# Routing and scatter of the first mixture moved into the latent attention, one region of rows per expert

### What is the reference?

```python
def _moe(h, gate_w, w1, w2):
    B, S, D = h.shape
    t = h.reshape(B * S, D)                      # 4608 tokens of 256
    logits = t @ gate_w
    top_v, top_i = jax.lax.top_k(logits, TOP_K)  # TOP_K = 2 of 8
    gates = jax.nn.softmax(top_v, axis=-1)
    combine = jnp.zeros((T, N_EXP), t.dtype).at[jnp.arange(T)[:, None], top_i].add(gates)
    hid = jax.nn.silu(jnp.einsum('td,edh->teh', t, w1))
    ye = jnp.einsum('teh,ehd->ted', hid, w2)
    out = jnp.einsum('te,ted->td', combine, ye)
x = x + _mla(_rmsnorm(x, g1), Wq, Wdkv, Wuk, Wuv, Wo)
x = x + _moe(_rmsnorm(x, g2), gate_w, w1, w2)
```

### Which lines change?

Each expert gets a region of 4608 rows in `xs`, so the slot of a token depends on its expert and on how many tokens chose that expert before it. With that the picking, counting and scatter of image b-1 are done during image b of the latent attention, and those of the last image in the block after it. The chunks read `xs` at a row that SP loads to a register, and the slots for the later gather are shifted back to the packed order of `ys`. `xs` grows from 12800 to 40960 rows; SP issues its zero stores, now 64, spread over the images of the attention. The POOL program of the latent attention is unrolled over the images. The first mixture's logits of all tokens are no longer kept.

```diff
@@ attention: sync
+            sp.wait_ge(zero_done, 1)
+            xs = keep["xs"].rearrange("(n p) d -> p n d", p=128)
+            some = 5
+            parts = xs.shape[1] // some
+            for i in range(parts):
+                sp.wait_ge(k_low.sem, i * KE * B // parts + 1)
+                sp.dma_start(xs[:, some * i:some * i + some], zero[:, :, :].to_broadcast([128, some, D])).then_inc(xs_zeroed, 16)
+            sp.wait_ge(xs_zeroed, 16 * parts)
@@ attention: scalar
-            act.wait_ge(zero_done, 1)
-            xs = keep["xs"].rearrange("(n p) d -> n p d", p=128)
-            for i in range(0, xs.shape[0], 5):
-                act.dma_start(xs[i:i + 5].rearrange("n p d -> p n d"), zero[:, :, :].to_broadcast([128, 5, D])).then_inc(xs_zeroed, 16)
             act.wait_ge(v_zeroed, 4)
...
-            act.wait_ge(xs_zeroed, 16 * (xs.shape[0] // 5))
@@ latent attention
-    W_AT, O_AT, T_AT, G_AT = 18, 19, 22, 23
+    P_AT, N_AT, W_AT, O_AT, T_AT, G_AT = 10, 16, 18, 19, 22, 23
...
+        order += [("n", 0)] if hd == N_AT else []
@@ latent attention: gpsimd
-            with pool.Fori(0, B) as b:
+            for b in range(B):
                 prepare(at_turn(b))
+                if b:
+                    pool.wait_ge(picked.sem, picked.now(b, 1))
+                    arrive.pool_mask(pool, ch)
+                    pool.sem_inc(chosen.sem, 1)
+                    pool.wait_ge(placed.sem, placed.now(b, 1))
+                    if b > 1:
+                        pool.wait_ge(scattered.sem, scattered.now(b - 1, 0))
+                    arrive.pool_slots(pool, ch, b - 1).then_inc(slotted.sem, 1)
+                    pool.wait_ge(slotted.sem, slotted.now(b, 0))
+                    pool.wait_ge(rows_done.sem, rows_done.now(b - 1, 1))
+                    arrive.pool_scatter(pool, rows, keep["xs"], b - 1, scattered.sem)
                 rms2.pool_inverse(pool, mean_sq2[:, :], sq2_done, rms_eps, minus_half, at_now(b))
@@ latent attention: tensor
+            def places(pe, b):
+                pe.wait_ge(chosen.sem, chosen.now(b, 0))
+                u = at_use("n", 0)
+                ring.claim(pe, b, u)
+                arrive.pe_places(pe, ring.bank(u)).then_inc(counted.sem, 1)
@@ latent attention: vector
-                    O_AT: add, T_AT - 1: routed_rows, G_AT: logits_copy}
+                    P_AT: pick_first, P_AT + 2: pick_second, N_AT: places, O_AT: add, T_AT - 1: routed_rows, G_AT: logits_copy}
@@
+class Arrivals:
+    NE = 8
...
+    def dve_pick(self, dve, ch, src, top, to):
+        ch.link(dve.tensor_reduce(top, src[:, :, :], AX.X, ALU.max))
+        ch.link(dve.tensor_tensor(self.pick[:, :, :], src[:, :, :], self.wide(top), ALU.is_ge))
+        ch.link(dve.tensor_tensor(self.pick[:, :, :], self.pick[:, :, :], self.each(self.rank[:, :]), ALU.mult))
+        ch.link(dve.tensor_reduce(self.best[:, :], self.pick[:, :, :], AX.X, ALU.max))
+        ch.link(dve.tensor_tensor(to[:, :, :], self.pick[:, :, :], self.wide(self.best[:, :]), ALU.is_equal))
...
+    def pool_mask(self, pool, ch):
+        ch.link(pool.tensor_tensor(self.mask[:, :, :], self.first[:, :, :], self.second[:, :, :], ALU.add))
+        ch.link(pool.tensor_tensor(self.until[:, 0], self.until[:, NJ], self.zero[:, :], ALU.add))
+        for j in range(NJ):
+            ch.link(pool.tensor_tensor(self.until[:, j + 1], self.until[:, j], self.mask[:, j], ALU.add))
+
+    def pe_places(self, pe, bank):
+        n = NJ * self.NE
+        pe.matmul(bank[0:TR, 0:n], self.tri[:, :], self.mask[:, :, :], start=True, stop=False)
+        return pe.matmul(bank[0:TR, 0:n], self.ones[0:TR, 0:TR], self.until[:, 0:NJ], start=False, stop=True)
+
+    def pool_slots(self, pool, ch, b):
+        for i, chosen in enumerate((self.first, self.second)):
+            ch.link(pool.tensor_tensor(self.sums[:, :, :], self.place[:, :, :], chosen[:, :, :], ALU.mult))
+            n = self.NE
+            while n > 2:
+                n //= 2
+                ch.link(pool.tensor_tensor(self.sums[:, :, 0:n], self.sums[:, :, 0:n], self.sums[:, :, n:2 * n], ALU.add))
+            ch.link(pool.tensor_tensor(self.slot_f[:, i].unsqueeze(2), self.sums[:, :, 0:1], self.sums[:, :, 1:2], ALU.add))
...
+    def pool_scatter(self, pool, rows, dram, b, done):
+        for j in range(NJ):
+            for i in range(2):
+                pool.indirect_dma_start(dram, bass.IndirectOffsetOnAxis(ap=self.slot_now[:, i, j:j + 1], axis=0),
+                                        rows[:, NJ * b + j], None).then_inc(done, 16)
@@ first mixture
-                pool_scatter(pool, rt.slot, rows, xs, SLOTS0 - 1, scattered, (slots_done, 1))
+                pool.wait_ge(picked, 1)
+                arrive.pool_mask(pool, ch)
+                pool.sem_inc(chosen, 1)
+                pool.wait_ge(placed, 1)
+                arrive.pool_slots(pool, ch, B - 1).then_inc(slots_done, 1)
+                pool.wait_ge(slots_done, 1)
+                arrive.pool_scatter(pool, rows, xs, B - 1, scattered)
+                pool.wait_ge(scattered, 16 * 2 * NJ)
...
-                ex.sp_program(sp, lambda b, i: chunk_rows(xs, b, 2, i, R),
+                def chunk(b, i):
+                    row = sp.value_load(x_row[0:1, bass.ds(b * 2 + i, 1)], min_val=0, max_val=SLOTS0 - N)
+                    return xs[bass.ds(row, N)].rearrange("(j p) d -> p j d", p=R)
```

More of the change, by code:

```diff
@@ L888, in _ @@
                 sp.dma_start(h[:, i * n:(i + 1) * n], h0[:, i * n:(i + 1) * n]).then_inc(h_in[i], 16)
+            sp.wait_ge(zero_done, 1)
+            xs = keep["xs"].rearrange("(n p) d -> p n d", p=128)
+            some = 5
+            parts = xs.shape[1] // some
+            assert parts * some == xs.shape[1]
+            for i in range(parts):
+                sp.wait_ge(k_low.sem, i * KE * B // parts + 1)
+                sp.dma_start(xs[:, some * i:some * i + some], zero[:, :, :].to_broadcast([128, some, D])).then_inc(xs_zeroed, 16)
+            sp.wait_ge(xs_zeroed, 16 * parts)
         @block.gpsimd
@@ L1164, in stage_latent @@
 def stage_latent(nc, A, keep, sem, sb, pb):
-    h, rows, ident, logits = keep["h"], keep["rows"], keep["ident"], keep["logits0"]
+    h, rows, ident, arrive = keep["h"], keep["rows"], keep["ident"], keep["arrive"]
     NH, HD, HP = 16, 16, 32
@@ L1244, in stage_latent @@
     logits_done = Tally(sem("logits_done"), 1, 1)
+    chosen, counted, placed = Tally(sem("chosen"), 1, 1), Tally(sem("lcounted"), 1), Tally(sem("placed"), 1)
+    picked, slotted = Tally(sem("picked"), 1), Tally(sem("slotted"), 1, 2)
+    arr_pool, scattered = sem("arr_pool"), Tally(sem("arr_scattered"), 16 * 2 * NJ)
+    picks = LoopChain(None, sem("picks"), 11)
     r_t_high, r_t_done = Tally(sem("r_t_high"), KD, KD), Tally(sem("r_t_done"), KD, KD)
@@ L1248, in stage_latent @@
                "s": lambda hd, i: (heads.exp_done, NJ * hd + 2 + i), "o": lambda i: (x1_done, 2 + i),
-               "t": lambda k: (t_t_done, k + 1), "g": lambda _: (logits_done, 1), "c": lambda _: (c_done, 2),
+               "t": lambda k: (t_t_done, k + 1), "g": lambda _: (logits_done, 1), "n": lambda _: (placed, 1), "c": lambda _: (c_done, 2),
                "r": lambda k: (r_t_done, k + 1), "w": lambda k: (o_t_done, k + 1),
@@ L1271, in stage_latent @@
     rms2 = Power(sem, sb, "rms2", ahead=0)
+    arr_consts = sem("arr_consts")
     w_in, consts, padded = sem("lat_w_in"), sem("lat_consts"), sem("padded")
@@ L1308, in prepare @@
                 rms1.pool_inverse(pool, mean_sq[:, :], sq_done, rms_eps, minus_half, at)
+            arrive.pool_consts(pool, arr_consts, pool_seen)
+            pool.wait_ge(arr_consts, 8)
+            pool.sem_inc(chosen.sem, chosen.ahead)
+            pool.sem_inc(slotted.sem, slotted.ahead)
+            ch = Chain(pool, arr_pool)
             prepare(at_first)
-            with pool.Fori(0, B) as b:
+            for b in range(B):
                 prepare(at_turn(b))
+                if b:
[9 more added lines that the diff above has]
+                    arrive.pool_scatter(pool, rows, keep["xs"], b - 1, scattered.sem)
                 rms2.pool_inverse(pool, mean_sq2[:, :], sq2_done, rms_eps, minus_half, at_now(b))
@@ L1320, in _ @@
                 pool.tensor_tensor(rows[:, slot(b)], t_rows[:, :, :], zero[:, :, :], ALU.add).then_inc(rows_done.sem, 1)
+            pool.wait_ge(scattered.sem, scattered.now(B - 1, 0))
         @block.scalar
@@ L1519, in _ @@
                 late[hd] = turn_z(g)
+            late[N_AT] = places
             late[W_AT] = turn_o
@@ L1619, in logits_copy, with pick_first, pick_second, places @@
                 dve.wait_ge(gated.sem, gated.now(b, 1))
-                dve.tensor_copy(logits[:, slot(b)], ring.bank(at_use("g", 0))[0:TR, 0:NJ * NE].rearrange("p (j e) -> p j e", e=NE))\
+                dve.tensor_copy(arrive.logits[:, :, :], ring.bank(at_use("g", 0))[0:TR, 0:NJ * NE].rearrange("p (j e) -> p j e", e=NE))\
                    .then_inc(logits_done.sem, 1)
```

(141 more changed lines are left out.)

5 lines of the change are left out of this document (1 added, 4 removed).

### Where does the old version spend its time?

The page is one execution under the profiler, slowest core; times in us unless marked ns, Lnnn a source line. Parts: engine busy times, 40 slices in busy tenths (PEclk is TensorE's granted clock), DMA queues, the critical chain, the costliest instruction groups (busy, mean ns, idle before and its releaser), DMA issues. The chain is left out here.

```text
span 4431.2 us, 85489 instructions
## 1 busy us (share of the span) xinstructions
PE 3587.9 (81%) x26274; PEld 3179.7 (72%) x26274; DVE 2800.0 (63%) x6520; ACT 2261.4 (51%) x5774; POOL 1244.0 (28%) x1630
## 2 busy tenths in 40 slices
PE   0099999999999969999999914996664149999989
PEld 0088988988988857777777713995443049899989
DVE  8377777777777756666666622664444864566556
ACT  0188888888878835555555502663221013344433
POOL 0044444444434401111110154223553034000034
PEclk9999999999999979999999956997776569999999
DMA  3822222222222200000000014652000011233333
GB/s 83 240 55 59 59 58 55 58 59 59 57 55 59 59 14 0 0 0 0 0 0 0 0 53 130 196 191 69 27 28 15 0 43 46 89 116 120 109 98 95
DMA packets 166608, 271.35 MB, mean 61 GB/s; under 512 B 28451, under 2 KB 101700, under 8 KB 165522
## 3 DMA queue, kind: packets, MB, share of 16 engines
q0 software_dynamic: 77088, 168.92, 14.6%
q1 hardware_dynamic: 74450, 88.04, 6.6%
q10 hardware_dynamic: 15008, 13.65, 0.9%
HBM read 124.04 MB, written 65.80 MB: 43 GB/s over the span
## 5 line engine op out<-in xcount | busy, mean ns | idle before, releaser
L618 ACT ACTIVATE lat_prob<-lring,lat_neg_max 96x96 f32<-96x96 f32 (+2 forms) x795 | 275.5, 413 | 378.8 <-DVE lat_neg_max L651 378.8
L477 POOL TENSOR_SCALAR attn_prob<-attn_prob,attn_inv_sum 96x288 f32<-96x288 f32 x259 | 259.0, 1000 | 736.5 <-DVE attn_inv_sum L496 736.4
L446 ACT ACTIVATE attn_prob<-ring,attn_neg_max 96x288 f32<-96x288 f32 x777 | 374.7, 488 | 118.6 <-DVE attn_neg_max L490 117.0
L651 DVE TENSOR_REDUCE lat_neg_max<-lring 96x1 f32<-96x96 f32 (+2 forms) x795 | 235.2, 347 | 170.5 <-PE lring L574 166.3
L490 DVE TENSOR_REDUCE attn_neg_max<-ring 96x1 f32<-96x288 f32 x777 | 306.1, 445 | 10.1 <-PE ring L404 4.7
L907 POOL DMA_DIRECT2D k_t<-k_of_pair x524 | 275.5, 537 | 111.0 <-DVE k_of_pair L1095 77.4
L591 PE MATMUL lat_p_o<-lat_prob_t,lv 96*32 96x288 f32 (+2 forms) x1578 | 305.8, 330 | 0.0
L404 PE MATMUL ring<-k_t,q_t 128*96 128x288 f32 x1554 | 273.6, 310 | 5.0 <-DVE q_t L1095 2.2
L119 DVE TENSOR_TENSOR attn_prob_t<-attn_p_t,attn_prob_t 96x864 fp32r<-96x864 f32 x257 | 268.3, 1044 | 0.0
L573 PE MATMUL lring<-lk_t,lq_t 128*96 128x96 f32 (+2 forms) x1590 | 265.1, 291 | 3.2 <-ACT t_t L1336 2.5
L417 PE MATMUL attn_p_t<-ident,attn_prob 96*96 96x96 f32 x2322 | 240.4, 249 | 31.4 <-DVE attn_prob_t L119 25.8
(11 more groups left out here) (421 smaller groups left out, 11576.7 us busy)
## 6 DMA issues: line engine op xcount, KB each, us to landing
k_t<-k_of_pair POOLq DMA_DIRECT2D x524, 144.0 KB, 2.9
ex_raw<-in_L_ffn_ew POOLq DMA_DIRECT2D x48, 512.0 KB, 4.5
xs<-zero_rows ACTq DMA_DIRECT2D x20, 640.0 KB, 8.7
ex_x<-xs SPq DMA_DIRECT2D x32, 384.0 KB, 5.9
ys<-ex_y SPq DMA_DIRECT2D x32, 384.0 KB, 2.6
ex_x<-xs SPq DMA_DIRECT2D x32, 360.0 KB, 5.5
ys<-ex_y SPq DMA_DIRECT2D x32, 360.0 KB, 4.7
sh_x<-rows SPq DMA_DIRECT2D x32, 288.0 KB, 3.6
```

What stands on the lines that cost most here:

```text
L446: act.activation(self.prob[:, hd % 2, j], self.scores(hd, j), ACT.Exp, bias=self.neg_max[:, hd % 2, j:j + 1], accum_out=self.row_sum[:, hd ...
L477: pool.tensor_scalar(p, p, self.inv_sum[:, hd % 2, 2:3], None, ALU.mult).then_inc(self.scaled2.sem, 1)
L618: act.activation(self.prob[:, hd % 2, self.row[j]:self.row[j] + TR * (j + 1)], self.place(hd, j), ACT.Exp, bias=self.neg_max[:, hd % 2, j: ...
L651: dve.tensor_reduce(self.neg_max[:, hd % 2, j:j + 1], self.place(hd, j), AX.X, ALU.max, negate=True).then_inc(self.max_done.sem, 1)
```

### What were the times without the change?

| | us |
|---|---|
| median of 3 runs | 4442.51 (4433.4 to 4443.17) |
| profiled execution | 4432.77, span 4431.2 |
| PE busy | 3587.9 (81%) |
| DVE busy | 2800.0 (63%) |
| ACT busy | 2261.4 (51%) |
| POOL busy | 1244.0 (28%) |

### What was expected?

Two stretches without matmuls, ACT's zero stores at the start and the gap before the first mixture, were taken to set the change's worth: 4442.5 - 36 - 117 + 12 = 4301; predicted 4302 us, range 4282 to 4332.

### Faster or slower?

Run time went down by 3.1%.

The changed kernel takes 4300.4 us (median of 4 executions, 4289.2 to 4307.7), the kernel before 4438.1 us (4 executions, 4433.4 to 4443.2). The ratio is 0.9687, 95% interval [0.9661, 0.9713]. The profiled execution took 4302.5 us, with a span of 4300.9 us where the kernel before has 4431.2 us. In the profiles PE is the matmul engine, DVE the vector engine, ACT the scalar engine and POOL GpSimd; SP here starts transfers. A q behind a name stands for the engine's sequencer.

The account below looks back on a forecast made before the run.

Parts of the forecast that it names:

- The gap: Between latent attention and first mixture: 6 scatters instead of 96 and picking on fewer columns save 117 us.
- The first term: Between latent attention and mixture: scatters start 1.22 us apart, so 6 instead of 96 save 110 us.
- the second: Between logits and slots: picking on 24 columns instead of 384 turns some 20 us into about 12.
- the unchanged end: Behind the scatters, before the mixture: landing, the block's end and the first load stay at about 13 us.
- The start: Early attention: with zero stores on SP, ACT waits only for v_zeroed, so x_t starts some 36 us earlier.
- Zero stores spread over the attention: Attention: 64 stores instead of 20, keys copied three head steps ahead, so nothing is charged.
- The latent attention: Its 16 images: added DVE, matmul and POOL work mostly hides; 0.8 us charged per image, 12 us in all.
- The strongest way to end slower: Latent attention: DVE's chains and late POOL hold PE up 10 us per image, about 4460 with zero traffic; slower 0.02.

### Why was the prediction right, and where two errors cancelled?

The changed kernel is 138 us faster (4438.1 to 4300.4 us). The main cause is the serial stretch of 96 scatters between latent attention and mixture, 1.22 us each, of which 90 went under the latent attention. With picking and counting left there and only the 96 scatters put back to the end, the kernel took 4409.0 us instead of 4300.4, and that stretch was 141.8 us instead of 27.8. The second cause is ACT's issuing of the zero stores at the start: moved to SP alone, in the kernel before, it gave 4403.5 us against 4435.8. The forecast was 4302 us.

- **The gap, from the last logits to the mixture's first transpose, was said to shrink by 117 us: 110 by 90 scatters at 1.22 us, 8 by arithmetic on fewer columns, with landing, block end and first load unchanged at 13 us.** It shrank by 124.0, from 151.7 to 27.8. The first term holds: 110.9 us less between slots and last scatter. So does the second, 7.1 us less from logits to slots, but partly by luck: the arithmetic gave 10.7 us, and DVE's wait at the entry of the block took 3.6 of them back (4.68 instead of 1.12 us), a wait that varies between the runs for a reason left open. The step that missed is the unchanged end: from the start of the last scatter to the first transpose it went from 14.0 to 8.0 us. POOL's next operation waited 9.8 us behind 96 scatters, whether in the kernel before or in the one with the scatters put back, and 2.4 us behind 6; what follows took 1.4 us more, in part because SP starts the load of the first chunk, whose row now comes from a register, 1.1 us behind POOL's operation where it was 0.3.
- **The start was said to come 36 us earlier, since ACT would next wait only for zeros that DVE had nearly written.** ACT's first copy of the input for the projections did come 35.0 us earlier, but the first scores only 30.0. The step that missed: three loads of h, the rows of the images, were still under way, and DVE sat idle 8.9 us before its first operation on the keys, until they had landed. Before, ACT's issuing had hidden them. The Trainium skill, DMA: Bandwidth & Descriptors, Issuing engines are not separate DMA queues, says that initiating a DMA takes an engine's sequencer a time that is usually small beside the DMA itself. One of the 20 issues agrees, with a median of 1.7 us beside a median of 8.7 us to landing. All 20 in a row held ACT for 38.8 us, and that was on the path; with the stores spread out on SP, an issue took 0.37 us.
- **Zero stores spread over the attention were said to cost nothing, though 64 instead of 20.** They cost nothing: 1324.4 us from the first to the last score, 1326.1 before. The key copies landed in a median of 3.0 us and 4.4 at most, before in 2.9 and 4.7.
- **The latent attention was said to lose 0.8 us per image, 12 us in all, since PE runs ahead of the small DVE operations and POOL has idle time.** An image went from 58.50 to 59.34 us, 13.3 us in the whole stage. The size was right and the reason partly another: 0.35 us is PE's own two matmuls (left out, an image takes 59.00), 0.27 is a new wait of PE for the copy of the logits, because the order in which the four PSUM banks are used was filled up from 57 to 60, and 0.2 us stay open. Issuing the scatters on POOL costs nothing in an undisturbed image: 59.40 us without them, 59.34 with them, 59.33 with twice as many.
- **The drop of the clock was missing in the forecast.** In the profiled execution the granted clock was 0.50 for some 27 us, with PE busy 9.1 to 10 of every 10 us around it; it cost 11.6 us in one image, which makes the latent attention's loss 24.9 us instead of 12. In the traces it goes with the scatters: none in the four profiles without them in the loop, one to five drops in each of the four with them. The means isn't shown, and chance isn't quite excluded, with one traced execution for each run. In the changed kernel without any routing in the latent attention the time was 4278.6 us.
- **The strongest way to end slower, POOL coming late and PE held up by 10 us per image,** did not happen: POOL still waits 8.5 us for its input behind the scatters, 1.1 us when each is issued twice. The mechanism is real, though: with each issued twice, one image had POOL late, and PE waited 2.3 us.

So the total agrees to 2 us partly by luck: its terms are off by up to 13 us, and two errors cancel. Between the two profiled executions the terms add up to 130 us and not to 141: 6 us less at the start and 13 us more lost in the latent attention, against 7 us more in the gap and 1 in the attention. The other error is the time that it all was taken from, 4442.5 us for the kernel before, whose profiled execution took 4432.8: 10 us less.

### What carries over to other kernels?

Where one engine issues a long run of small transfers at a stage's seam while all others stand still, price it as count times pitch (here 96 x 1.22 us) plus what the block's end takes behind it, and move it under the stage before, if the engine that issues it has idle time there: that took 124 us out of the gap and cost 13 us by longer images, and some 5 to 12 more by clock drops. Look in the same way at the first instructions of a stage: bulk stores issued by an engine that has the first work to do delay it by their issuing alone. When such a wait goes, the next one hidden behind it shows; list what else is in flight then. A program order that is filled up to a multiple of the banks can turn one use more into a wait elsewhere. Compare such a stage image by image: here a mean would have mixed 0.84 us of work and waits with a clock drop in one image.

### What did the runs show of the hardware that was not expected?

- TensorE's granted clock fell from its upper level, 2.4 GHz, to the lower, 1.2 GHz (0.50 in the profile), while PE had been busy 9 to 10 us of every 10, and stayed there for up to some 27 us. It happened only where POOL scattered rows in the same loop, more often with twice the scatters (6 images instead of 1 to 4). A drop costs an image 1.6 to 11.6 us. The Trainium skill, TensorE: Matmul & The Clock Gate, What's actually happening, names the same two levels and gives the lower one to an idle engine; the levels agree with these rows, the condition doesn't, since PE was not idle here, and the measurement decides.
- The time from the last scatter to POOL's next operation grows with the number of scatters in the block: 2.4 us of waiting behind 6, 9.8 us behind 96, each in two kernels.
- The entry to the block after the latent attention took 4.7 us of waiting in three profiles (the changed kernel twice, and without the counting matmuls) and 1.1 to 1.6 us in the five others, one of which has the most scatters. That is 3.5 us whose cause stays open.
